# A graph transformer layer on one core: the graph layers' bias moves into the source rows, GpSimd's two passes over the results go, and 125-partition transfers are issued as 112 and 13

## The chip, the cores and the metric

The kernel runs on one core of a Trainium2 chip. The metric is the device time of one execution in microseconds, lower is better. The engines named are TensorE (PE, with its weight loads PEld), VectorE (DVE), ScalarE (ACT), GpSimd (POOL) and SyncE (SP), which here only issues transfers.

## The reference, cut to what matters

The whole layer is a graph part, a linear-attention part and a neuron feed-forward part over 1250 nodes of width 768. The change touches the graph part, three attention layers of four heads of 192 columns each, all fed by the same `x1`:

```python
def gat_conv(x, src, dst, W, a_src, a_dst, b):
    h = (x @ W).reshape(N, H, C)                      # N 1250, H 4, C 192
    as_n = (h * a_src).sum(-1)
    ad_n = (h * a_dst).sum(-1)
    e = jax.nn.leaky_relu(as_n[src] + ad_n[dst], 0.2)
    m = jax.ops.segment_max(e, dst, num_segments=N)
    p = jnp.exp(e - m[dst])
    s = jax.ops.segment_sum(p, dst, num_segments=N)
    alpha = p / (s[dst] + 1e-16)
    out = jax.ops.segment_sum(alpha[:, :, None] * h[src], dst, num_segments=N)
    return out.reshape(N, H * C) + b
x1 = jax.nn.relu(x @ W_ah + b_ah)
xs = [jax.nn.relu(gat_conv(x1, src, dst, W, a_s, a_d, b)) for W, a_s, a_d, b in layers]   # 3 layers
```

Every node has an edge to itself, so the weights `alpha` into a node sum to 1 (up to the 1e-16), and a bias added to each row of `h` gives the same sum as a bias added at the end.

## The kernel before, in words

The nodes are cut into 10 tiles of 125, so most tiles use 125 of the 128 partitions. The program is a row of blocks, each with an instruction stream for each engine and a barrier at its end: `front`, `mix`, `lift`, `graph`, `join`, and then the feed-forward part. Inside a block the streams are tied by semaphores alone, and the order in each stream is that of the code.

- `front` loads all of `x` (3750 KB) with one transfer of 125 partitions, normalizes it (DVE L109 is the first instruction that reads it) and computes the values of the linear attention. At its side SP zeroes two tables of 1250 x 1250 edge counts in memory (L182), 10 transfers of 1220.7 KB. The scatter of the edges into them follows in `mix`.
- `lift` computes `x1` transposed (PE L849), multiplies the layer weights with the attention vectors on DVE (L957, L959, twelve times each, input `li_w` and `li_arow`), gets the score rows from them (PE L857), turns the ten row tiles of the count table into a mask (SP L804 loads tile s into one of two buffers once tile s-2 is transposed, DVE L967 adds the identity, PE L868 transposes, DVE L972 writes the mask), finds each node's maximum on DVE (L989, 120 times), and beside that makes the source rows `h` of all 12 heads on PE (L888, 36 matmuls of 384 columns for each of 30 tiles). POOL splits `x1` for these (L835, L838).
- `graph` is the message passing. A head takes 10 steps, one for each source tile; a step is ACT L1101, DVE L1135, ACT L1119, DVE L1163 and 10 matmuls on PE (L1200, two records each, so x20), through a ring of 4 buffers. Before the first head, SP fetches `ub`, `vb` and `h` of head 0 (L1052 to L1054), then the whole count table in 5 pieces of 1220.7 KB (L1058), then the bias broadcast to 125 partitions (L1061), then head 1. DVE needs a new piece of the table every second step of head 0 (L1177). Later SP fetches head n+2 when PE is done with head n. A head's sums are taken from PSUM by ACT (L1109, after two steps of the next head), scaled by DVE (L1148, ten instructions), and then POOL adds the bias (L1081), takes the maximum with 0 (L1085), and sends the 937.5 KB to memory (L1088), where `join` reads them (L1246).

Of the kernel before, what the change touches and what calls it, by code (L numbers as in the profile page):

```python
# [732 lines left out]
def lift(nc, g):  # L733
# [3 lines left out]
    with ExitStack() as ctx:  # L737
# [45 lines left out]
        with nc.Block() as block:  # L783
            @block.sync
            def _(sp):
# [55 lines left out]
            def _(e):  # L841
# [100 lines left out]
            def _(e):  # L942
# [62 lines left out]
def graph(nc, g):  # L1005
# [16 lines left out]
    with ExitStack() as ctx:  # L1022
# [22 lines left out]
        a_ok, t_ok, e_ok, p_ok, mm, acc_out, node_ok, dve = (  # L1045
            sem(n) for n in ("a_ok", "t_ok", "e_ok", "p_ok", "mm", "acc_out", "node_ok", "dve"))

        with nc.Block() as block:
            @block.sync
            def _(sp):  # L1050
# [19 lines left out]
                sp.wait_ge(wo_in, 16)  # L1070

            @block.gpsimd
            def _(e):
# [1 line left out]
                nodes = g.node.rearrange("(t p) (i c) -> p t i c", p=T, c=GC)
                e.wait_ge(b_in, 48)
                with e.Fori(0, GI // 2) as i:
                    for p in range(2):
                        n = i * 2 + p
                        e.wait_ge(sc_ok, n + 1)  # L1080
# [1406 lines left out]
```

## Time and profile before

| | before |
|---|---|
| median of 3 runs | 3226.94 us (3220.97 to 3230.5) |
| the profiled execution, its own time | 3228.72 us |
| its span | 3227.2 us |
| mean granted clock of TensorE | 0.905 |
| PE busy | 2595.2 us (80%) |
| DVE busy | 1924.3 us (60%) |
| ACT busy | 1117.4 us (35%) |
| POOL busy | 851.9 us (26%) |
| mean transfer rate | 60 GB/s |

Busy time is the sum of an engine's instructions; instructions of one engine overlap a little at their ends. The clock is given as a share of 2.4 GHz, so 0.50 is 1.2 GHz. The DMA share is the mean busy share of the core's 16 transfer engines: 0.32 is five of them busy all the time, if the others do nothing. By blocks `front` takes about 177 us, `mix` to 745, `lift` to 1143, `graph` to 1750, and the rest is `join` and the feed-forward part.

### The profile page before, as it was taken

To read this page: it belongs to the slowest core of one execution; us is meant where nothing else is said; L and a number is where in the kernel's file an instruction comes from. 1 tells how busy PE (TensorE), PEld (TensorE's weight loads), DVE (VectorE), ACT (ScalarE), POOL (GpSimd) and SP (SyncE) were. 2 spreads that over 40 slices of the span, in tenths; PEclk is the share of its full clock that TensorE was granted. 3 is DMA by queue.
4 is the path that set the end of the run, shared out by engine and by line. 5 is a ranking of instruction groups with operands and counts; after the bars stand their busy time and mean duration, and the time that the engine had idled before them with its cause. 6 is when DMAs were issued, how large, how long until landed. Compare 5 with 4: busy or idle time off the path is not lost. (4 is left out here: it accounts for less than half of the span.)

```text
span 3227.2 us, 39825 instructions
## 1 busy us (share of the span) xinstructions
PE 2595.2 (80%) x14187; PEld 2235.9 (69%) x14187; DVE 1924.3 (60%) x3031; ACT 1117.4 (35%) x2133; POOL 851.9 (26%) x451
## 2 busy tenths in 40 slices
PE   2978888898696737888883897899698899889576
PEld 1757766785496736777883797444488898888576
DVE  4834444535589936989883323433387678668332
ACT  0124444420111125556662111111075567556021
POOL 2368888100054401333223000001112202210001
PEclk9989999999798968989986899899799999999788
DMA  4222222414232222222222332300100000001201
GB/s 138 96 52 11 11 11 11 78 34 156 84 106 88 71 105 90 73 73 73 79 81 82 115 110 88 118 18 15 28 19 18 18 0 18 18 0 42 85 27 59
DMA packets 179724, 193.77 MB, mean 60 GB/s; under 512 B 80400, under 2 KB 142982, under 8 KB 178377
## 3 DMA queue, kind: packets, MB, share of 16 engines
q1 hardware_dynamic: 84749, 147.29, 13.8%
q0 software_dynamic: 78944, 31.44, 5.8%
q10 hardware_dynamic: 15934, 13.88, 1.4%
q8 instruction: 44, 0.72, 0.1%
q14 instruction: 53, 0.43, 0.0%
HBM read 137.04 MB, written 61.31 MB: 61 GB/s over the span
## 5 line engine op out<-in xcount | busy, mean ns | idle before, releaser
L1200 PE MATMUL gr_acc<-gr_h,gr_ring 125*125 125x193 f32 x2400 | 435.3, 346 | 144.9 <-DVE gr_ring L1163 138.5
L1200 PEld LDWEIGHTS gr_acc<-gr_h,gr_ring 125*125 125x125 f32 x2400 | 423.6, 200 | 156.7 <-DVE gr_ring L1163 106.8
L1135 DVE SCALAR_TENSOR_TENSOR gr_ring<-gr_vb,as,gr_ring 125x1250 f32<-125x1250 f32 x120 | 225.7, 1882 | 67.0 <-ACT gr_ring L1101 67.0
L1974 ACT ACTIVATE at_A<-at_S,at_nmax 125x416 f32<-125x416 f32 x360 | 214.0, 611 | 66.6 <-DVE at_nmax L2013 66.6
L989 DVE CUSTOM_DVE_ANT_0 li_junk<-li_cnt,li_maskT 125x1250 f32<-125x1250 f32 x120 | 221.3, 1844 | 9.2 <-DMA li_cnt<-score_rows 5.5
L2020 DVE TENSOR_TENSOR at_pl<-at_S,at_ph 125x375 fp32r<-125x375 f32 x360 | 190.2, 583 | 60.6 <-ACT at_ph L1967 60.6
L1698 PE MATMUL ro_PR<-ro_basis,ro_stage 128*125 128x512 f32 x480 | 213.0, 594 | 0.0
L1163 DVE SCALAR_TENSOR_TENSOR gr_ring<-gr_ring,gr_cnt 125x1250 f32<-125x1250 f32 x120 | 210.8, 1757 | 0.0
L1101 ACT ACTIVATE gr_ring<-gr_ub,asad 125x1250 f32<-125x1250 f32 x120 | 160.7, 1340 | 109.5 <-PE gr_acc L1200 79.4
L2013 DVE TENSOR_REDUCE at_nmax<-at_S 125x1 f32<-125x1254 f32 x120 | 175.7, 1464 | 34.4 <-PE at_S L1873 24.9
L1119 ACT ACTIVATE gr_ring<-gr_ring 125x1250 f32<-125x1250 f32 x120 | 149.1, 1243 | 130.1 <-DVE gr_ring L1135 130.1
L1967 ACT ACTIVATE at_ph<-at_S 125x375 fp32r<-125x375 f32 x360 | 163.5, 521 | 65.8 <-PE at_S L1910 65.5
L1081 POOL TENSOR_TENSOR gr_node<-gr_node,gr_bias 125x1920 f32<-125x1920 f32 x12 | 78.2, 6516 | 407.5 <-DVE gr_node L1148 407.5
L352 POOL DMA_INDIRECT edge_table<-edge_add,edge_cell x80 | 166.7, 2084 | 42.2 <-issue 24.2
L352 POOL DMA_INDIRECT edge_table_odd<-edge_add,edge_cell x80 | 164.3, 2053 | 27.3 <-issue 27.3
L1872 PE MATMUL at_S<-at_kh,at_qq 128*125 128x418 f32 x360 | 150.8, 419 | 15.7 <-DVE at_kl L2007 8.4
L1698 PEld LDWEIGHTS ro_PR<-ro_basis,ro_stage 128*125 128x125 f32 x480 | 88.0, 190 | 100.5 <-issue 100.5
L1910 PE MATMUL at_S<-ident,at_A 125*125 125x125 f32 x1200 | 154.8, 274 | 3.1 <-ACT at_A L1974 3.1
L1910 PEld LDWEIGHTS at_S<-ident,at_A 125*125 125x125 f32 x1200 | 150.2, 188 | 9.2 <-ACT at_A L1974 8.1
L1353 DVE TENSOR_TENSOR jo_sl<-jo_TR,jo_sh 128x750 fp32r<-128x750 f32 x30 | 27.8, 939 | 179.4 <-ACT jo_sh L1334 179.4
L1873 PE MATMUL at_S<-at_kl,at_qq 128*125 128x418 f32 x360 | 132.8, 369 | 0.0
L1318 PE MATMUL jo_O<-jo_wh,jo_sh 128*125 128x384 f32 x360 | 125.2, 348 | 5.7 <-DVE jo_sl L1353 5.7
(385 smaller groups left out, 5999.9 us busy)
## 6 DMA issues: line engine op xcount, KB each, us to landing
gnn_h<-li_ho ACTq DMA_DIRECT2D x30, 375.0 KB
gr_h<-gnn_h SPq DMA_DIRECT2D x12, 937.5 KB
gnn_nodes<-gr_node POOLq DMA_DIRECT2D x12, 937.5 KB, 13.5
jo_node<-gnn_nodes SPq DMA_DIRECT2D x30, 375.0 KB
li_cnt<-score_rows SPq DMA_DIRECT2D x12, 610.4 KB
gr_ub<-score_uv SPq DMA_DIRECT2D x12, 610.4 KB
gr_vb<-score_uv SPq DMA_DIRECT2D x12, 610.4 KB
li_w<-in_L_gnn_W_dram SPq DMA_DIRECT2D x3, 2304.0 KB, 11.8
```

Of the source, the lines that this page charges most:

```text
L352: e.indirect_dma_start(out=tables[b % 2], out_offset=bass.IndirectOffsetOnAxis(ap=g.edge_cell[:, b:b + 1].bitcast(U32), axis=0), in_=g.edg ...
L989: seq.step(e.tensor_tensor_reduce(junk[:], srow[:, i % 2], maskT[:, d], 1.0, NEG, ALU.add, ALU.max, top[:, i % 2, d:d + 1]))
L1101: e.activation(ring[:, j % RING], ub[:, p], ACT.Identity, bias=g.asad[:, s, bass.ds(i * 2 + p, 1)]).then_inc(a_ok, 1)
L1135: e.scalar_tensor_tensor(out=ring[:, j % RING], in0=vb[:, j // NT], scalar=g.as02[:, j % NT, bass.ds(i * 2 + j // NT, 1)], in1=ring[:, j % ...
L1163: e.scalar_tensor_tensor(out=ring[:, j % RING], in0=ring[:, j % RING], scalar=1.0, in1=cnt[:, j % NT], op0=ALU.min, op1=ALU.mult).then_inc ...
L1200: ins = e.matmul(acc[0:T, d // 2, d % 2 * 256:d % 2 * 256 + HC], ring[:, j % RING, tile(d)], h[:, p, s], start=(s == 0 and d % 2 == 0), st ...
L1698: ins = e.matmul(PR[0:T, c].rearrange("p (n r) -> p n r", r=RANK), stage[:, p, k], basis[:, c * NPB:(c + 1) * NPB, k * RANK:(k + 1) * RANK ...
L1910: ins = e.transpose(S[0:T, u % 2, b, c * T:(c + 1) * T], A[:, u % 2, t * T:(t + 1) * T], g.ident[0:T, 0:T])
L1967: e.activation(*turned(ph, u, b), ACT.Copy).then_inc(at_a, 1)
L1974: e.activation(A[:, s % 2, b * CS:b * CS + n], S[0:T, s % 2, b, 0:n], ACT.Exp, bias=nmax[:, s % 2:s % 2 + 1], accum_out=part[:, s % SLOTS, ...
L2013: e.tensor_reduce(nmax[:, s % 2:s % 2 + 1], S[0:T, s % 2, :, 0:CW], AX.XY, ALU.max, negate=True).then_inc(max_ok, 1)
L2020: e.tensor_tensor(out, transposed, turned(ph, u, b)[0].bitcast(F32), ALU.subtract).then_inc(at_v, 1)
```

## The change

It has three parts.

1. A helper `load_rows` issues a transfer as two, partitions 0 to 111 and 112 to 124. It is used for `x`, for the zeroing of the two tables, for the ten count tiles in `lift` and for the five count pieces in `graph`. The fetches of `ub`, `vb` and `h`, the score rows in `lift` and all that is sent from 125 partitions stay single.
2. The bias goes into the rows of `h`. In `lift` three transfers bring it into 33 partitions each, DVE writes a high and a low part into partitions 0 and 32 of `bias_parts` (six copies and three subtractions of one partition, ahead of its first multiplication), and each group of 18 matmuls gets a 19th with `bias_ones` (64 x 125) and 384 columns of `bias_parts`.
3. In `graph` POOL's addition, maximum and transfer go. DVE L1148 gets the maximum with 0 as its second operation, and SP issues the transfer of the results. The 125-partition load of the bias goes too.

```diff
+def load_rows(e, out, in_, sem):
+
+    for rows in (slice(0, SPLIT), slice(SPLIT, T)):
+        e.dma_start(out[rows], in_[rows]).then_inc(sem, 16)
...
-                sp.dma_start(x[:], node_view(g.x)).then_inc(x_in, 16)
+                load_rows(sp, x[:], node_view(g.x), x_in)
...
-                        sp.dma_start(cells[q], zeros[:]).then_inc(g.table_sem, 16)
+                        load_rows(sp, cells[q], zeros[:], g.table_sem)
...
                 for i in range(GL):
+                    sp.dma_start(bias_raw[i], BIAS[i].partition_broadcast(33)).then_inc(bias_in, 16)
+                for i in range(GL):
                     for c in range(2):
...
-                    sp.dma_start(cnt[:, s % 2], g.table[s * T * N:(s + 1) * T * N].rearrange("(p n) o -> p (n o)", p=T)
-                                 ).then_inc(cnt_in[s % 2], 16)
+                    load_rows(sp, cnt[:, s % 2], g.table[s * T * N:(s + 1) * T * N].rearrange("(p n) o -> p (n o)", p=T), cnt_in[s % 2])
...
+                e.memset(bias_parts[:].bitcast(F32), 0.0).then_inc(bias_zero, 1)
+                e.memset(bias_ones[:].bitcast(F32), 1.0).then_inc(bias_zero, 1)
...
-                                        ins = e.matmul(bank[0:T, c * 512:c * 512 + HALF], x[:, p, k], y[:, k, c * HALF:(c + 1) * HALF],
-                                                       start=(k == 0 and x is xs and y is HIGH[l]), stop=(k == KT - 1 and x is xl))
+                                        e.matmul(bank[0:T, c * 512:c * 512 + HALF], x[:, p, k], y[:, k, c * HALF:(c + 1) * HALF],
+                                                 start=(k == 0 and x is xs and y is HIGH[l]), stop=False)
+                                ins = e.matmul(bank[0:T, c * 512:c * 512 + HALF], bias_ones[:],
+                                               bias_parts[:, layer, c * HALF:(c + 1) * HALF], start=False, stop=True)
...
-                    sp.dma_start(cnt[:, 2 * q:2 * q + 2], g.table[2 * q * T * N:2 * (q + 1) * T * N].rearrange(
-                        "(t p n) o -> p t (n o)", p=T, n=N)).then_inc(cnt_in[q], 16)
-                for i, b in enumerate((g.gnn_b0, g.gnn_b1, g.gnn_b2)):
-                    sp.dma_start(bias[:, i * D:(i + 1) * D], b.partition_broadcast(T)).then_inc(b_in, 16)
+                    load_rows(sp, cnt[:, 2 * q:2 * q + 2], g.table[2 * q * T * N:2 * (q + 1) * T * N].rearrange(
+                        "(t p n) o -> p t (n o)", p=T, n=N), cnt_in[q])
...
-                        ins = e.tensor_scalar(node[:, p, d], raw[:, d, 0:GC], rec[:, d:d + 1], None, ALU.mult)
+                        ins = e.tensor_scalar(node[:, p, d], raw[:, d, 0:GC], rec[:, d:d + 1], 0.0, ALU.mult, ALU.max)
```

On SP, one turn of the loop in `graph` that fetches the heads (half of it, for one of the two buffers) stood so; `gr_mm` is the count of PE's finished steps.

```order
L1052 ISA [waits gr_mm]
L1052 DMA gr_ub<-score_uv 125x1250
L1053 ISA
L1053 DMA gr_vb<-score_uv 125x1250
L1054 ISA
L1054 DMA gr_h<-gnn_h 125x10x192
```

In the changed kernel the same place reads so; `gr_sc_ok` is the count of heads that DVE has scaled.

```order
L1079 ISA [waits gr_mm]
L1079 DMA gr_ub<-score_uv 125x1250
L1080 ISA
L1080 DMA gr_vb<-score_uv 125x1250
L1081 ISA
L1081 DMA gr_h<-gnn_h 125x10x192
L1092 ISA [waits gr_sc_ok]
L1092 DMA gnn_nodes<-gr_node 125x10x192
```

A wait for DVE and one transfer have come in ahead of the next head's fetch; behind the loop two more such transfers stand behind the load of the output weights.

On DVE, `lift` now begins with these rows, where before the first of them was the multiplication into `li_prod`:

```order
L975 CAST li_bias_parts<-li_ho 1x768 [waits li_bias_zero,li_bias_in]
L976 CAST li_bias_parts<-li_ho 1x768
L975 CAST li_bias_parts<-li_ho 1x768
L976 CAST li_bias_parts<-li_ho 1x768
L975 CAST li_bias_parts<-li_junk 1x768
L976 CAST li_bias_parts<-li_junk 1x768
L979 TENSOR_TENSOR li_bias_parts<-li_ho,li_bias_parts 1x768 [waits li_bias_hi]
L979 TENSOR_TENSOR li_bias_parts<-li_ho,li_bias_parts 1x768
L979 TENSOR_TENSOR li_bias_parts<-li_junk,li_bias_parts 1x768
L986 TENSOR_TENSOR li_prod<-li_w,li_arow 128x2304 [waits li_ar_in0,li_w_in0]
```

Nine instructions on one partition stand ahead of the twelve multiplications and reductions, and wait for the three bias transfers.

## Rows read from the trace of the kernel before

**Rows 1.** Stretches: start:end, length, busy of PE, PEld, DVE, ACT, POOL, clock, share, GB/s

```profile
10.00:15.00 5.00, 0.00 (x0) 0.00 (x0) 0.00 (x0) 0.00 (x0) 1.32 (x2) 1.00 0.32 127
34.00:35.00 1.00, 0.00 (x0) 0.00 (x0) 0.00 (x0) 0.00 (x0) 0.00 (x0) 1.00 1.05 221
...
160.00:180.00 20.00, 15.38 (x78) 13.36 (x76) 9.06 (x40) 1.62 (x2) 5.10 (x8) 0.98 0.02 5
757.00:758.00 1.00, 1.00 (x4) 0.47 (x3) 0.00 (x0) 0.00 (x0) 0.00 (x0) 1.00 1.05 409
1344.00:1346.00 2.00, 1.55 (x10) 1.26 (x9) 2.00 (x3) 1.90 (x2) 2.00 (x1) 1.00 0.34 106
```

**Rows 2.** Timeline, start of `front`: start, length, engine, line, operation [idle before, releaser]

```profile
37.50 9.30 DVE L109 BATCH_NORM_STATS2 fr_stats<-fr_x 125x6 f32<-125x384 f32 x20 [37.50 <-DMA fr_x<-in_x_dram]
```

**Rows 3.** Timeline, end of `mix` and start of `lift`, DVE and PE

```profile
676.37 0.96 DVE L728 COPY mx_res<-mx_DD 125x768 f32<-125x768 f32 x1 [5.37 <-PE mx_DD L575]
...
764.67 2.56 DVE L957 TENSOR_TENSOR li_prod<-li_w,li_arow 128x2304 f32<-128x2304 f32 x1 [25.36 <-DMA li_arow<-in_L_gnn_a_src_dram]
...
826.83 0.49 DVE L967 TENSOR_TENSOR li_cnt<-li_cnt,ident 125x125 f32<-125x125 f32 x2
828.51 12.75 PE L857 MATMUL li_A<-li_x1T,li_watt 128*24 128x512 f32 x36 [1.48 <-ACT li_x1T L904]
```

**Rows 4.** Timeline of DVE in the mask loop of `lift`

```profile
849.95 0.29 DVE L967 TENSOR_TENSOR li_cnt<-li_cnt,ident 125x125 f32<-125x125 f32 x1 [5.78 <-DMA li_cnt<-edge_table]
...
860.03 0.29 DVE L967 TENSOR_TENSOR li_cnt<-li_cnt,ident 125x125 f32<-125x125 f32 x1 [3.67 <-DMA li_cnt<-edge_table]
```

**Rows 5.** Waits in `lift`: who waits for whom, us in total, times, longest

```profile
DVE li_cnt L967 <- DMA li_cnt<-edge_table: 20.2, 6, 5.8
...
PE li_A L895 <- DVE li_uv L1000: 26.2, 1, 26.2
```

**Rows 6.** Groups by form, the matmuls of the source rows in `lift`: busy, mean ns

```profile
L888 PE MATMUL li_B<-li_wlow,li_xs 128*125 128x384 f32 x180 | 60.5, 336 | 0.0
```

**Rows 7.** Timeline, head 0 of `graph` and the start of head 1

```profile
1173.89 0.49 DVE L1177 TENSOR_TENSOR gr_cnt<-gr_cnt,ident 125x125 f32<-125x125 f32 x2 [37.10 <-DMA gr_cnt<-edge_table]
...
1183.47 0.49 DVE L1177 TENSOR_TENSOR gr_cnt<-gr_cnt,ident 125x125 f32<-125x125 f32 x2 [4.85 <-DMA gr_cnt<-edge_table]
...
1178.89 5.49 PE L1200 MATMUL gr_acc<-gr_h,gr_ring 125*125 125x193 f32 x20 [39.78 <-DVE gr_ring L1163]
...
1230.78 1.34 ACT L1101 ACTIVATE gr_ring<-gr_ub,asad 125x1250 f32<-125x1250 f32 x1 [15.39 <-DMA gr_vb<-score_uv]
...
1242.07 16.60 PE L1200 MATMUL gr_acc<-gr_h,gr_ring 125*125 125x193 f32 x100 [0.58 <-ACT gr_raw L1109]
```

**Rows 8.** Timeline of one later head in `graph`, PE and POOL

```profile
1328.44 16.61 PE L1200 MATMUL gr_acc<-gr_h,gr_ring 125*125 125x193 f32 x100 [0.58 <-ACT gr_raw L1109]
1345.49 3.53 PE L1200 MATMUL gr_acc<-gr_h,gr_ring 125*125 125x193 f32 x20 [0.45 <-DVE gr_ring L1163]
1355.63 15.67 PE L1200 MATMUL gr_acc<-gr_h,gr_ring 125*125 125x193 f32 x80 [6.60 <-DVE gr_ring L1163]
1371.88 1.41 PE L1200 MATMUL gr_acc<-gr_h,gr_ring 125*125 125x193 f32 x7 [0.58 <-ACT gr_raw L1109]
...
1342.82 6.73 POOL L1081 TENSOR_TENSOR gr_node<-gr_node,gr_bias 125x1920 f32<-125x1920 f32 x1 [26.75 <-DVE gr_node L1148]
```

**Rows 9.** DVE's two lines of a step: duration in ns, min/median/max

```profile
L1135 DVE SCALAR_TENSOR_TENSOR gr_ring<-gr_vb,as,gr_ring x120: 1504/1517/5519, 1174.3 to 1706.1; 125x1250 f32<-125x1250 f32 x120
...
L1163 DVE SCALAR_TENSOR_TENSOR gr_ring<-gr_ring,gr_cnt x120: 1445/1453/4793, 1177.2 to 1708.9; 125x1250 f32<-125x1250 f32 x120
```

**Rows 10.** Timeline, end of `graph` and start of `join`, DVE and SP

```profile
1721.82 2.38 DVE L1148 TENSOR_SCALAR gr_node<-gr_raw,gr_rec 125x192 f32<-125x192 f32 x10
...
1750.28 0.66 SPq L1246 DMA_DIRECT2D jo_node<-gnn_nodes  x2
```

**Rows 11.** Waits of SP, end of `mix`

```profile
SPq L439 <- DMA mixer_out<-mx_res: 5.2, 1, 5.2
```

More of the change, by code:

```diff
@@ L89, in shared @@
     return [old] + [sb(*x) for x in later]
+SPLIT = 112
+def load_rows(e, out, in_, sem):
+    for rows in (slice(0, SPLIT), slice(SPLIT, T)):
+        e.dma_start(out[rows], in_[rows]).then_inc(sem, 16)
 def weight_view(w):
@@ L217, in _ @@
                 seq = Tally(e, dve)
-                e.wait_ge(x_in, 16)
+                e.wait_ge(x_in, 32)
                 norm_stats(e, seq, x, stats, mv, veps).then_inc(var_ok, 1)
@@ L765, in lift @@
         ho = sb("ho", [T, 2, D])
+        BP = 64
+        bias_parts = sb("bias_parts", [BP, GL, D], F32R)
+        bias_raw = (ho[0:33, 0], ho[0:33, 1], junk[0:33, 0:D])
+        bias_ones = sb("bias_ones", [BP, T], F32R)
+        bias_in, bias_zero, bias_hi, bias_ok = sem("bias_in"), sem("bias_zero"), sem("bias_hi"), sem("bias_ok")
+        BIAS = (g.gnn_b0, g.gnn_b1, g.gnn_b2)
         A, B, C = ps("A", [128, 3 * 512]), ps("B", [128, 3 * 512]), ps("C", [128, 2, 512])
@@ L874, in _ @@
                 e.wait_ge(mt_ok, NT)
+                e.wait_ge(bias_ok, GL)
                 e.sem_inc(h_mm, 1)
@@ L948, in low @@
                     e.tensor_tensor(wlow[:, l % 2], w[:, l % 2], HIGH[l][:].bitcast(F32), ALU.subtract).then_inc(wl_ok, 1)
+                e.wait_ge(bias_in, 16 * GL)
+                e.wait_ge(bias_zero, 2)
+                for i, raw in enumerate(bias_raw):
+                    e.tensor_copy(bias_parts[0:1, i], raw[0:1]).then_inc(bias_hi, 1)
+                    e.tensor_copy(bias_parts[32:33, i], raw[32:33]).then_inc(bias_hi, 1)
+                e.wait_ge(bias_hi, 2 * GL)
+                for i, raw in enumerate(bias_raw):
+                    e.tensor_tensor(bias_parts[32:33, i], raw[32:33], bias_parts[32:33, i].bitcast(F32), ALU.subtract).then_inc(bias_ok, 1)
                 for i in range(GL):
@@ L1030, in graph @@
         ring = sb("ring", [T, RING, N])
-        bias = sb("bias", [T, GI * GC])
         node = sb("node", [T, 2, NT, GC])
@@ L1037, in graph @@
         acc = ps("acc", [128, 5, 512])
-        cnt_in, b_in = [sem(f"cnt_in{q}") for q in range(NT // 2)], sem("b_in")
-        started = sem("started")
-        den_ok, rec_ok, sc_ok, bi_ok = sem("den_ok"), sem("rec_ok"), sem("sc_ok"), sem("bi_ok")
+        cnt_in = [sem(f"cnt_in{q}") for q in range(NT // 2)]
+        den_ok, rec_ok, sc_ok = sem("den_ok"), sem("rec_ok"), sem("sc_ok")
         uv_in = [sem("uv_in0"), sem("uv_in1")]
@@ L1044, in graph @@
         ones_ok, loop_ok = sem("ones_ok"), sem("loop_ok")
-        a_ok, t_ok, e_ok, p_ok, mm, acc_out, node_ok, dve = (
-            sem(n) for n in ("a_ok", "t_ok", "e_ok", "p_ok", "mm", "acc_out", "node_ok", "dve"))
+        a_ok, t_ok, e_ok, p_ok, mm, acc_out = (
+            sem(n) for n in ("a_ok", "t_ok", "e_ok", "p_ok", "mm", "acc_out"))
         with nc.Block() as block:
@@ L1057, in _, with send @@
                 for q in range(NT // 2):
[L1058 to L1061 removed]
+                    load_rows(sp, cnt[:, 2 * q:2 * q + 2], g.table[2 * q * T * N:2 * (q + 1) * T * N].rearrange(
+                        "(t p n) o -> p t (n o)", p=T, n=N), cnt_in[q])
                 fetch(1, 1)
+                nodes = g.node.rearrange("(t p) (i c) -> p t i c", p=T, c=GC)
+                def send(n, p):
+                    sp.wait_ge(sc_ok, n + 1)
+                    sp.dma_start(nodes[:, :, bass.ds(n, 1), :].rearrange("p t i c -> p t (i c)"), node[:, p]).then_inc(sent[p], 16)
                 with sp.Fori(0, GI // 2 - 1) as i:
@@ L1067, in _ @@
                         fetch(i * 2 + p + 2, p)
+                        send(i * 2 + p, p)
                 sp.dma_start(wo_raw[:].rearrange("p c k n -> p (c k) n"), weight_view(g.gnn_W_out)[:, 0:2 * KC]).then_inc(wo_in, 16)
+                for p in range(2):
+                    send(GI - 2 + p, p)
+                for s in sent:
+                    sp.wait_ge(s, 16 * GI // 2)
                 sp.wait_ge(wo_in, 16)
@@ L1074, in _ @@
                 e.memset(h[:, :, :, GC:HC], 1.0).then_inc(ones_ok, 1)
[L1075 to L1080, printed above, removed]
-                        e.tensor_tensor(node[:, p], node[:, p], bias[:, bass.ds(n * GC, GC)].unsqueeze(1).to_broadcast([T, NT, GC]),
-                                        ALU.add).then_inc(bi_ok, 1)
-                        e.wait_ge(bi_ok, n + 1)
-                        e.sem_inc(started, 1)
-                        e.tensor_scalar(node[:, p], node[:, p], 0.0, None, ALU.max).then_inc(node_ok, 1)
-                        e.wait_ge(node_ok, n + 1)
-                        e.sem_inc(started, 1)
-                        e.dma_start(nodes[:, :, bass.ds(n, 1), :].rearrange("p t i c -> p t (i c)"), node[:, p]).then_inc(sent[p], 16)
-                for s in sent:
-                    e.wait_ge(s, 16 * GI // 2)
             @block.scalar
@@ L1174, in loops @@
                     if q < NT // 2:
-                        e.wait_ge(cnt_in[q], 16)
+                        e.wait_ge(cnt_in[q], 32)
                         for s in (2 * q, 2 * q + 1):
@@ L2427, in graph_transformer_layer @@
     g.out = out
-    g.TABLE_ZERO = 2 * 16 * (NT // 2 + 1)
+    g.TABLE_ZERO = 2 * 16 * (NT + 1)
     scratch = lambda n, s: nc.dram_tensor(n, s, F32, kind="Internal").ap()
```

2 lines of the change are left out of this document (1 added, 1 removed).

## The prediction

> **What bounds the kernel now.** I read the stretches of the trace first. In most of the kernel TensorE is the engine that others wait for, so a gain has to be found where it stands still. Three such places lie in what the change touches, and two causes stand behind them.
>
> The first cause is the rate of transfers from or to 125 partitions. While `x` alone is loaded, the share is 0.32 and the rate 127 GB/s: five of sixteen transfer engines, always busy. In loads of 128 partitions the share is 1.05 and the rate 409 GB/s [rows 1]. Nothing runs until `x` is there, at 37.5 us [rows 2]. DVE waits 20.2 us for the count tiles in `lift` [rows 5]. In head 0 of `graph` DVE gets its first piece of the table at 1173.89 and the next 9.58 us later, and ACT then waits 15.39 us for the vectors of head 1, which are queued behind table and bias [rows 7].
>
> The second cause is POOL. In a later head the first five steps take PE 16.61 us, 3.32 each. Then POOL starts its addition at 1342.82, and PE waits 6.60 us for DVE and takes 15.67 us for the last four steps, where 13.3 would do. The head is 43.44 us long [rows 8]. DVE's two instructions of a step take 1.5 and 1.45 us in the median, and 5.5 and 4.8 at worst [rows 9]; each is slow once a head, while POOL works. The last four steps are slow for a part of them: I read this as the lower of TensorE's two clock levels, reached while it stood still.
>
> **The change, part by part.** The profiled execution took 3228.7 us; the sum is made against that.
>
> *Load of x.* It has 3.84 MB: 9.4 us at 409 GB/s, 17.4 at 221, which is what sixteen engines gave at 34 us in `front` [rows 1]. With some 3 us of start and landing, DVE begins between 13.4 and 21.4 us instead of 37.5. I take 16.5, in the middle: **-21** (-16 to -24). All of `front` hangs on DVE's first instruction. The other loads (`src`, `dst`, the 2.36 MB of weights) are queued behind `x` and come earlier too. Zeroing the tables is hidden: at 160 to 180 us the rate is 5 GB/s while PE still works [rows 1], so it was done before the block's end, and it now gets faster.
>
> *Count tiles in `lift`.* A tile of 0.625 MB takes 4.9 us at 127 GB/s and 1.6 at the higher rate, 3.3 us less. Two buffers take turns, so each pair of tiles holds one such load (849.95 to 860.03, 10.1 us a pair [rows 4]). Four pairs give 13.2; in two of them a subtraction of DVE covers some of the load already, which takes about 2 off: **-11** (nothing to the 20.2 of the wait [rows 5]).
>
> *Bias on DVE in `lift`.* Six copies of 768 elements: a copy of this length took 0.96 us [rows 3]; ten scalings of 192 elements took 2.38 us, 0.24 each, so four of them, 0.95, are the same [rows 10]. A subtraction with two inputs is taken at 0.94 too. Less small overlaps, nine are 7 to 8.5 us. They wait for the three bias transfers, which land where the first `li_arow` did, at 764.67 [rows 3] (0.3 MB more at 409 GB/s, under 1 us). DVE's chain to 826.83 moves by 7.5, and had 1.7 us to spare against PE's L857 at 828.51 [rows 3]: **+6** (0 to +7). The bound of nothing would hold if one-partition instructions cost next to nothing.
>
> *The 60 added matmuls.* At 0.336 us each at most [rows 6] they are 20 us on PE. PE waits 26.2 us for DVE at the end of `lift` [rows 5], and before that for DVE's third low part, so they are hidden: 0, or up to 20 if that cover were gone. POOL's two memsets fall into its idle time: 0.
>
> *Head 0 of `graph`.* The fetch of head 0 stays on five engines and stays ahead of the table. The first piece takes 1.25 MB / 409 = 3.1 us instead of 9.6 after it, so DVE starts 6.5 earlier, at 1167.4, and PE 5.0 later [rows 7], at 1172.4. From then on pieces come every 3.1 us against 6.6 for two steps. The first step takes 5.49 at the lower clock [rows 7], nine take 29.9, handing over takes 0.8: head 1 starts at 1208.6 instead of 1242.07. The vectors of head 1 are issued behind the table: the head's own fetch ends at 1173.89 - 9.6 = 1164.3, the table takes 15.5 and the vectors 9.6, which is 1189, in time. **-33.5** (-25 to -36).
>
> *Heads 1 to 11.* Without POOL, a head is 16.61 + 0.45 + 16.6 + 0.14 + 0.58 = 34.4 us, with the two short waits for DVE and ACT of [rows 8] left in. DVE has 10 x 2.8 + 2.9 = 31 us of work in it, close below. 43.44 - 34.4 = 9.0, times 11: **-99.5**. The nearest other reading is that only the 6.60 us stall goes and the clock does not stay up: -72.6.
>
> *DVE's added maximum* is the second operation of an instruction that has one: 0 (at worst the 2.38 us twelve times over again, of which each head would hide most).
>
> *SP's new wait.* Behind `gr_sc_ok` stands the next head's fetch, for which ACT would wait. DVE has scaled a head some 14 us after PE has left it (PE begins the next at 1328.44, POOL gets it at 1342.82 [rows 8]); the next fetch is due 34 us after the one before. The fetch has 2.21 MB, some 19 us at 127 and 106 GB/s, and the results 0.96 MB, 9.1 us at the 106 of a five-engine transfer in short rows [rows 1]: 28 us of 34. 0.
>
> *End of `graph`.* From the last scaling's end, 1724.20, to `join` it is 26.1 us [rows 10], with POOL's two passes and its transfer. Now a transfer of 9.1 us follows at once, and about 2.7 us to start and land (a wait of 5.2 for 0.39 MB [rows 11], of which 3 are flow): 11.8. **-14** (-10 to -16).
>
> The sum: -21 - 11 + 6 - 33.5 - 99.5 - 14 = -173.0, and 3228.7 - 173.0 = 3055.7. The profiled execution is 1.8 above the median of the runs, so 3054.
>
> The Trainium skill has a rule on the first cause (DMA: Bandwidth & Descriptors, Why a DMA increments its semaphore by 16 and not by 1): a transfer runs on the largest number up to 16 that divides its outermost sizes, so 125 gives 5, 112 gives 16 and 13 gives 13. Row and rule agree on 125; the 13 no row here shows, and if it held, the sum stands.
>
> **The rivals.**
>
> A. *Two transfers serialize, and the split buys nothing.* For it: SP issues both on one queue. Against it: 128 partitions do get the share 1.05 [rows 1]. Then the terms for `x` and the count tiles are 0, and head 0 gains only the 8.9 us of the bias loads (1.15 MB at 130 GB/s) that stood ahead of head 1: 3228.7 + 6 - 9 - 99.5 - 14 = 3112. The Trainium skill says as much of two transfers to disjoint halves of the partitions (DMA: Bandwidth & Descriptors, Rules for kernel authors): don't bother, they share the same engines. 0.07.
>
> B. *The 13 partitions go through one engine.* At 26 GB/s (130 / 5), their 0.4 MB of `x` take 15.4 us behind 8.3 of that engine's own part, so `x` lands at 27: -10.5. A count tile takes 3.9 instead of 4.9: -4. A table piece comes every 7.8 us: -25. With the rest: 3228.7 - 10.5 - 4 + 6 - 25 - 99.5 - 14 = 3082. 0.12.
>
> C. *The clock does not stay up, or DVE becomes the bound,* since its 31 us lie close under PE's 34: heads gain 6.6 instead of 9.0, which gives 3082 as well. Against it: PE runs five steps in a row at 3.32 already. 0.10.
>
> D. *Slower: the results choke the fetches.* Both now share five engines. The head is then as long as both transfers. Over 11 heads this eats all other gains (73.5 us) once a head exceeds 43.4 + 6.7 = 50 us, that is once the results take over 31 us, 31 GB/s. At 25 GB/s they take 38 and the head 57: 3228.7 - 73.5 + 11 x 13.6 = 3305. Against it: rows as short as these ran at 106 GB/s in the fetch of `h` [rows 1]. 0.02.
>
> E. Something else, such as DVE's nine instructions or the added matmuls costing far more, with a time still below before: 0.07.
>
> **How the numbers follow.** The forecast has 0.62, its own range is 3040 to 3070. The range for 8 in 10 reaches over B and C to 3092, and down to 3036 by the low ends of the loads; A and D lie outside. About 0.3%, 10 us, is what a measurement of this kernel can tell from no change. All cases but D are faster by more: 0.97 faster, 0.01 same, 0.02 slower.
>
> **What would show it.** DVE's first instruction on `x` at about 16.5 us with a share near 1 before it (27 by B, 37 by A). DVE's wait for count tiles in `lift` at about half. DVE's first multiplication in `lift` about 7 us later against the block's start. A second count piece in `graph` about 3 us after the first, with nobody waiting for it. No L1135 or L1163 instruction far above 1.6 us, heads 34.4 us apart, clock 1.00 in them. `join` 12 us after the last scaling. I would be most wrong if a head came out at 37 us or more: 11 times that difference is the largest term.

## The result, and the profile after

The changed kernel takes **3060.65 us** (median of 4 runs, 3058.37 to 3069.23) against 3225.18 for the kernel before beside it: ratio **0.9494, 95% interval 0.947 to 0.9518**. The forecast was 3054, with 3036 to 3092 as its range. A second visit to a chip gave the same ratio, 0.9494 (0.9478 to 0.9509), and 3063.89 us. The profiled execution took 3069.23 us, span 3067.7, clock 0.927, and against its own span of 3227.2 the gain is 159.5 us where the sum had 173.0. By blocks `front` gave 14.5 us, `mix` 0, `lift` 0, `graph` 146.0, and the rest gave back about 1.

Line numbers are those of the changed kernel. They are 9 higher than before up to `mix`, and 15 to 29 higher from `lift` on.

Start of `front` (stretches with the columns of [rows 1], then DVE's first row):

```profile
2.00:5.00 3.00, 0.00 (x0) 0.00 (x0) 0.00 (x0) 0.27 (x1) 2.85 (x5) 1.00 0.98 248
...
16.00:21.00 5.00, 0.00 (x0) 0.00 (x0) 0.00 (x0) 0.00 (x0) 0.00 (x0) 1.00 1.04 99
```

```profile
22.58 1.94 DVE L118 BATCH_NORM_STATS2 fr_stats<-fr_x 125x6 f32<-125x384 f32 x4 [22.58 <-DMA fr_x<-in_x_dram]
```

The share is 1 from the start, as forecast, but the rate is 248 GB/s and at the end 99, not the 409 of [rows 1]. DVE starts at 22.58 instead of 37.50 [rows 2]; in the eight profiles of kernels with this load in two it starts between 22.58 and 23.66.

`lift`, whose block starts at 730.90 (before 745.24): DVE and PE up to the mask, then two stretches of PE's long group:

```profile
753.93 0.55 DVE L975 CAST li_bias_parts<-li_ho 1x768 fp32r<-1x768 f32 x1 [28.92 <-DMA li_junk<-in_L_gnn_b_dram]
...
760.13 2.56 DVE L986 TENSOR_TENSOR li_prod<-li_w,li_arow 128x2304 f32<-128x2304 f32 x1
```

```profile
822.56 15.54 PE L875 MATMUL li_A<-li_x1T,li_watt 128*24 128x512 f32 x36 [9.43 <-DVE li_watt L988]
```

```profile
822.60:829.00 6.40, 6.40 (x9) 1.31 (x10) 0.43 (x2) 0.00 (x0) 0.00 (x0) 0.56 0.00 0
829.00:839.00 10.00, 10.00 (x36) 3.63 (x35) 0.00 (x0) 0.85 (x1) 0.00 (x0) 1.00 0.00 0
```

```profile
DVE li_cnt L996 <- DMA li_cnt<-edge_table: 8.2, 4, 3.3
PE li_A L916 <- DVE li_uv L1029: 19.4, 1, 19.4
```

Against the block's start the first multiplication comes 9.8 us later than in [rows 3]. PE, which waited 1.48 us there, waits 9.43, comes back at a granted clock of 0.56, which is mostly the lower level (0.50, 1.2 GHz), and takes 15.54 us instead of 12.75. The count tiles then cost DVE 8.2 us of waits instead of 20.2 [rows 5]. The wait of PE at the end shrank from 26.2 to 19.4 us, which is where the 60 added matmuls lie.

Head 0 of `graph` (block from 1128.79), then a later head, then DVE's two lines of a step with min/median/max in ns:

```profile
1158.18 0.49 DVE L1197 TENSOR_TENSOR gr_cnt<-gr_cnt,ident 125x125 f32<-125x125 f32 x2 [35.56 <-DMA gr_cnt<-edge_table]
...
1163.93 0.49 DVE L1197 TENSOR_TENSOR gr_cnt<-gr_cnt,ident 125x125 f32<-125x125 f32 x2 [1.02 <-DMA gr_cnt<-edge_table]
```

```profile
1163.15 34.38 PE L1220 MATMUL gr_acc<-gr_h,gr_ring 125*125 125x193 f32 x200 [38.22 <-DVE gr_ring L1183]
...
1300.60 16.61 PE L1220 MATMUL gr_acc<-gr_h,gr_ring 125*125 125x193 f32 x100 [0.58 <-ACT gr_raw L1129]
1317.66 16.60 PE L1220 MATMUL gr_acc<-gr_h,gr_ring 125*125 125x193 f32 x100 [0.45 <-DVE gr_ring L1183]
```

```profile
L1155 DVE SCALAR_TENSOR_TENSOR gr_ring<-gr_vb,as,gr_ring x120: 1504/1516/1523, 1158.6 to 1562.4; 125x1250 f32<-125x1250 f32 x120
...
L1183 DVE SCALAR_TENSOR_TENSOR gr_ring<-gr_ring,gr_cnt x120: 1445/1453/1461, 1161.4 to 1565.2; 125x1250 f32<-125x1250 f32 x120
```

```profile
1198.00:1560.00 362.00, 351.80 (x2119) 345.52 (x2120) 328.14 (x344) 282.92 (x267) 0.00 (x0) 1.00 0.28 96
```

The first piece is there 29.4 us after the block's start, before it was 31.0. The second comes 5.75 us behind the first (9.58 in [rows 7], 3.1 forecast), and PE runs head 0 without a wait. In later heads the stall of [rows 8] is gone, the slowest of 120 instructions is 7 to 8 ns above the median instead of 3 to 4 us [rows 9], and the clock stays at 1.00. SP's fetches are 34.2 us apart, before 43.5. End of `graph`:

```profile
1576.06 2.38 DVE L1168 TENSOR_SCALAR gr_node<-gr_raw,gr_rec 125x192 f32<-125x192 f32 x10
1578.46 0.28 SPq L1092 DMA_DIRECT2D gnn_nodes<-gr_node  x1
1590.07 0.68 SPq L1266 DMA_DIRECT2D jo_node<-gnn_nodes  x2
```

From the last scaling's end, 1578.44, to `join` it is 11.6 us, before 26.1 [rows 10].

### The profile page after: what moved, and what is told of

Its sections match the earlier page's. It is cut to its first block and busy times, and to the rows that moved or that the text cites. A ratio compares the mean times of both kernels' runs of the same rounds, so it can differ in the third digit from the quotient of the medians.

```text
span 3067.7 us, 39905 instructions
## 1 busy us (share of the span) xinstructions
PE 2592.6 (85%) x14247; PEld 2210.0 (72%) x14247; DVE 1849.5 (60%) x3040; ACT 1116.9 (36%) x2133; POOL 686.8 (22%) x417
## 5 line engine op out<-in xcount | busy, mean ns | idle before, releaser
L1220 PE MATMUL gr_acc<-gr_h,gr_ring 125*125 125x193 f32 x2400 | 399.7, 329 | 48.9 <-DVE gr_ring L1183 42.5
L1220 PEld LDWEIGHTS gr_acc<-gr_h,gr_ring 125*125 125x125 f32 x2400 | 392.8, 188 | 55.9 <-issue 38.7
L1155 DVE SCALAR_TENSOR_TENSOR gr_ring<-gr_vb,as,gr_ring 125x1250 f32<-125x1250 f32 x120 | 181.9, 1517 | 33.9 <-ACT gr_ring L1121 33.1
L1183 DVE SCALAR_TENSOR_TENSOR gr_ring<-gr_ring,gr_cnt 125x1250 f32<-125x1250 f32 x120 | 174.3, 1453 | 0.0
L1892 PE MATMUL at_S<-at_kh,at_qq 128*125 128x418 f32 x360 | 150.7, 419 | 15.7 <-DVE at_kl L2027 8.4
L1338 PE MATMUL jo_O<-jo_wh,jo_sl 128*125 128x384 f32 x360 | 122.7, 341 | 0.0
```

The costliest lines, as they stand in the source:

```text
L1155: e.scalar_tensor_tensor(out=ring[:, j % RING], in0=vb[:, j // NT], scalar=g.as02[:, j % NT, bass.ds(i * 2 + j // NT, 1)], in1=ring[:, j % ...
L1183: e.scalar_tensor_tensor(out=ring[:, j % RING], in0=ring[:, j % RING], scalar=1.0, in1=cnt[:, j % NT], op0=ALU.min, op1=ALU.mult).then_inc ...
L1220: ins = e.matmul(acc[0:T, d // 2, d % 2 * 256:d % 2 * 256 + HC], ring[:, j % RING, tile(d)], h[:, p, s], start=(s == 0 and d % 2 == 0), st ...
L1338: ins = e.matmul(O[0:T, p, hf, 0:HALF], x[:, u % 2, k], w[:, c * KT + k, hf * HALF:(hf + 1) * HALF], start=(c == 0 and k == 0 and x is sh ...
```

## The experiments

Theory: three gains add up, faster loads of 125 partitions, POOL off DVE's back, and a shorter end; and three terms were mis-sized. The rivals are those of the prediction, above all that the split buys nothing (A) or that the 13 partitions crawl through one engine (B).

**e1_split_only.** The kernel before, with `load_rows` alone.

```diff
-                sp.dma_start(x[:], node_view(g.x)).then_inc(x_in, 16)
+                load_rows(sp, x[:], node_view(g.x), x_in)
```

> The kernel before with part 1 alone: the loads of x, of the zeroed tables and of the count tiles as 112 and 13 partitions. My theory (13 partitions are spread over many engines, and the two transfers add up): front -14.5 us, mask loop of lift -10.8, and head 0 of graph about -27, since the bias loads of 1.15 MB still stand ahead of the vectors of head 1; the later heads stay at 43.4 us and the end at 26 us. That gives 3225 - 52 = 3173 us. Rival A (two transfers serialize, nothing gained): 3225. Rival B (13 partitions on one engine): 3225 - 10.5 - 4 - 25 = 3186, and the first count piece of a pair comes 7.8 us behind the other.

Measured: **3181.07 us, ratio 0.9859 (0.9843 to 0.9876)**. A is out. `front` and `mix` together are 15.9 us shorter, `lift` 11.5, later heads stay at 43.5 us. Head 0 (block start to the fetch of head 2) is 79.8 us against 98.7: 18.9 instead of 27. The bias transfers, whose cost the expectation had too small, were the miss. ACT's first row of head 1 and PE's wait behind it show it:

```profile
1184.75 1.34 ACT L1109 ACTIVATE gr_ring<-gr_ub,asad 125x1250 f32<-125x1250 f32 x1 [10.77 <-DMA gr_vb<-score_uv]
...
1189.07 6.11 PE L1208 MATMUL gr_acc<-gr_h,gr_ring 125*125 125x193 f32 x20 [7.80 <-DVE gr_ring L1171]
```

With the table fast, the vectors behind the bias are what comes late: ACT gets them 69.2 us after the block's start, in the changed kernel, which has no bias transfer here, 59.2.

**e2_no_split.** The changed kernel, with one transfer in `load_rows`.

```diff
-    for rows in (slice(0, SPLIT), slice(SPLIT, T)):
-        e.dma_start(out[rows], in_[rows]).then_inc(sem, 16)
+    e.dma_start(out, in_).then_inc(sem, 32)
```

> The changed kernel with every such load as one transfer of 125 partitions again, all else as changed. My theory: the split's three gains come back as costs, x +14.5 us, mask loop +10.8, head 0 of graph about +21 (90 us instead of 69); later heads stay at 34.2 us and the end at 11.6 us: 3061 + 46 = 3107 us. If the faster heads needed the split too (because a faster load is needed to keep them fed), later heads would be above 34.2 us and the time above 3120. If the split did nothing: 3061.

Measured: **3108.75 us, ratio 0.964 (0.9624 to 0.9656)**, within 2 us of my theory: the first DVE instruction at 37.07, `lift` 8.5 us longer than in the changed kernel, head 0 88.0 us, later heads 34.2. The stages cost less than expected, though (`front` 11.2 us instead of 14.5, `lift` 8.5 instead of 10.8, head 0 19.1 instead of 21): the two profiled executions are only 37.8 us apart, the medians 48.1, as that of the changed kernel lies 8.6 above its median. So the heads' gain needs no split. The split alone gives 44.6 us, all else alone 116.9, both 164.5: nearly a plain sum.

**e3_bias_late.** The changed kernel, with the bias transfers behind the first two attention vectors and DVE's nine instructions in the second turn of the mask loop.

```diff
-                for i in range(GL):
-                    sp.dma_start(bias_raw[i], BIAS[i].partition_broadcast(33)).then_inc(bias_in, 16)
...
+                    if i == 0:
+                        for j in range(GL):
+                            sp.dma_start(bias_raw[j], BIAS[j].partition_broadcast(33)).then_inc(bias_in, 16)
...
                 for s in range(NT + 1):
+                    if s == 1:
+                        e.wait_ge(bias_in, 16 * GL)
```

> The changed kernel with the three bias transfers issued behind the first pair of attention vectors, and DVE's nine bias instructions moved into the second turn of the mask loop of lift, where DVE waits for TensorE. My theory: DVE's chain to PE is as long as before the change again, PE's wait of 9.4 us ahead of its first mask-side matmuls and its lower clock behind it go away, so the first mask comes some 97 us after the block's start instead of 108.5, and the 6 us of bias work disappear in DVE's wait: -10 to -11 us, 3050. Rival: the mask loop is then bound by DVE, the nine instructions come back in full (6 us) and only the 3.6 us of the late landing and part of the clock are won: -4 us, 3057. Rival: bias work was not what delayed the mask: 3061.

Measured: **3054.25 us, ratio 0.9471 (0.9455 to 0.9486)**, 6 to 10 below the changed kernel's two medians; `lift` is 387.0 us against 397.9 and 396.9, so 10 to 11 shorter, as expected. PE waits 1.48 us and takes 12.75 again, and behind the nine instructions DVE still waits for PE's transposes:

```profile
814.73 12.75 PE L876 MATMUL li_A<-li_x1T,li_watt 128*24 128x512 f32 x36 [1.48 <-ACT li_x1T L926]
```

```profile
820.66 0.94 DVE L998 TENSOR_TENSOR li_bias_parts<-li_junk,li_bias_parts 1x768 fp32r<-1x768 f32 x1
828.80 1.59 DVE L1003 TENSOR_SCALAR li_maskT<-li_B 125x500 bf16<-125x500 f32 x3 [7.21 <-PE li_B L887]
```

**e8_no_bias.** The changed kernel with no bias in message passing, so its results are not the layer's. Beside the matmuls shown here, it leaves out the bias transfers, DVE's nine instructions and PE's wait for them.

```diff
-                                ins = e.matmul(bank[0:T, c * 512:c * 512 + HALF], bias_ones[:],
-                                               bias_parts[:, layer, c * HALF:(c + 1) * HALF], start=False, stop=True)
```

> The changed kernel without any bias in message passing: no bias transfers, no work of DVE on it, and none of the 60 added matmuls. My theory: lift is 10.9 us shorter than in the changed kernel (387.0), just as with the late bias, so the late bias leaves nothing of its cost and the added matmuls cost nothing: 3050 to 3054 us. Rival: the matmuls cost their own time (60 x 0.17 us of TensorE's rate = 10 us, or part of it) and lift gets down to 377 to 383, and the time to 3044 to 3050.

Measured: **3053.33 us, ratio 0.9464 (0.9447 to 0.948)**, `lift` 386.2 us. That is the late bias again within 1 us: the 60 matmuls are hidden, and PE's wait for DVE at the end of `lift` is 26.7 us without them, 19.4 with them (in the changed kernel and with the late bias alike).

**e4_relu_pool.** The changed kernel, with the maximum back on POOL, one pass a head, and SP's transfer of the results behind that pass.

```diff
+                        e.tensor_scalar(node[:, p], node[:, p], 0.0, None, ALU.max).then_inc(relu_ok, 1)
...
-                        ins = e.tensor_scalar(node[:, p, d], raw[:, d, 0:GC], rec[:, d:d + 1], 0.0, ALU.mult, ALU.max)
+                        ins = e.tensor_scalar(node[:, p, d], raw[:, d, 0:GC], rec[:, d:d + 1], None, ALU.mult)
```

> The changed kernel with the maximum with zero back on POOL as one pass of 6.0 us a head; SP sends the result behind it, DVE scales without the maximum, and nothing else runs on POOL. My theory: a pass on POOL stretches the one DVE instruction that is issued beside it until the pass ends, so one instruction a head (not two) takes about 5 us, PE waits some 3 us for DVE instead of 6.6, and a head takes 37 to 38 us (34.2 without POOL, 43.4 with two passes): 11 x 3.3 = 36 us more than the changed kernel, 3097. If the head's other 2.4 us of before came from TensorE's lower clock after any wait of some us, the head is nearer 39.5 and the time 3120. Rival (only the two-input addition of POOL stalls DVE, or it was POOL's issue of transfers): heads stay at 34.2 us, 3061.

Measured: **3106.51 us, ratio 0.9635 (0.9616 to 0.9655)**. One head, DVE, POOL and PE:

```profile
1323.45 1.51 DVE L1162 SCALAR_TENSOR_TENSOR gr_ring<-gr_vb,as,gr_ring 125x1250 f32<-125x1250 f32 x1
1324.88 1.45 DVE L1190 SCALAR_TENSOR_TENSOR gr_ring<-gr_ring,gr_cnt 125x1250 f32<-125x1250 f32 x1
1326.25 4.78 DVE L1162 SCALAR_TENSOR_TENSOR gr_ring<-gr_vb,as,gr_ring 125x1250 f32<-125x1250 f32 x1
```

```profile
1323.72 7.50 POOL L1117 TENSOR_SCALAR gr_node<-gr_node 125x1920 f32<-125x1920 f32 x1 [29.53 <-DVE gr_node L1175]
...
1614.26 5.03 POOL L1117 TENSOR_SCALAR gr_node<-gr_node 125x1920 f32<-125x1920 f32 x1 [19.70 <-DVE gr_node L1175]
```

```profile
1369.48 14.91 PE L1227 MATMUL gr_acc<-gr_h,gr_ring 125*125 125x193 f32 x80 [2.53 <-DVE gr_ring L1190]
...
1408.09 13.34 PE L1227 MATMUL gr_acc<-gr_h,gr_ring 125*125 125x193 f32 x80 [2.53 <-DVE gr_ring L1190]
```

Each head has one slow instruction of DVE, and it ends at 1331.03, where POOL's pass ends (1331.22). The pass takes 7.50 us beside DVE and 5.03 alone in the last head: both lose. The two instructions of DVE that overlap the first 2.5 us of the pass run at full speed (1.51 and 1.45 us), the third takes 4.78, so POOL seems to lose first and DVE then. The Trainium skill has a cause for it (SBUF — State Buffer, SBUF: two separate sides): the two share one port pair when DVE has two inputs in SBUF and POOL reads there, and whoever starts holds it for the whole instruction. The order in these rows agrees. That the loser blocks fully they do not show: held back to the end of the pass, a DVE instruction of 1.51 us should have ended about 1.5 us behind it (an estimate), and this one ended 0.19 ahead. PE's wait is 2.53 us; in some heads the last steps take 13.34 us, a head 37.0, in others 14.91, a head 38.6. A wait of 2.5 us costs the clock sometimes, the 6.6 us before [rows 8] cost it in the head shown, and the mean clock over the heads was 0.91. The time is 9 us above what I had expected: 5.3 of it is the last head's pass, which stands alone at the end of `graph` (16.9 us from the last scaling to `join` instead of 11.6) and which I had left out, some 2 are those slower heads, and the rest is within what head 0 varies by (68.9 and 71.1 us in the two profiles of the changed kernel). POOL's addition and its issue of the transfer were not put back alone, so how the rest of the 9.2 us a head divides between them is not shown.

**m_dma and m_dma2.** Transfers alone, no part of the layer.

> No part of the layer: transfers alone, each waited for, four times each, of the shapes in this kernel (x of 125, 112, 13, 120, 5, 64, 96 and 29 partitions, pairs of 112 and 13 and of 96 and 29, the weight of 128, the biases to 33 and 125 partitions, table tiles, results), ahead of them the start of the changed kernel: x in two and the weight behind it. My theory: x to 125 partitions takes 31 us or so (127 GB/s), to 112 about 10, to 13 about 3 to 4 (thirteen engines), a pair about 12; the pair with the weight 18 to 20 us. Rival B: the 13 partitions go through one engine at 26 GB/s and take 15 us or more. Rival A: 112 takes as long as 125. The first pair, cold, tells whether its 20 us in the changed kernel lie in a first touch of the data (then later pairs are faster) or in the split itself (then all are alike).

Issues of the first (start, length): x to 125 partitions, 112, 13, 120 (L57 to L63), the pair of 112 and 13 (L75, L76), and 96 with 29 (L78, L79). L65 and L81 only end what stands ahead of them:

```profile
28.33 0.28 SPq L57 DMA_DIRECT2D x_tile<-in_x_dram  x1
60.31 0.31 SPq L59 DMA_DIRECT2D x_tile<-in_x_dram  x1
76.98 0.31 SPq L61 DMA_DIRECT2D x_tile<-in_x_dram  x1
83.24 0.33 SPq L63 DMA_DIRECT2D x_tile<-in_x_dram  x1
104.41 0.26 SPq L65 DMA_DIRECT2D x_tile<-in_x_dram  x1
...
183.08 0.32 SPq L75 DMA_DIRECT2D x_tile<-in_x_dram  x1
183.44 0.58 SPq L76 DMA_DIRECT2D x_tile<-in_x_dram  x1
...
202.91 0.31 SPq L78 DMA_DIRECT2D x_tile<-in_x_dram  x1
203.27 0.42 SPq L79 DMA_DIRECT2D x_tile<-in_x_dram  x1
252.94 0.31 SPq L81 DMA_DIRECT2D x_tile<-in_x_dram  x1
```

From issue to next issue: 125 partitions 32.0 us, 112 partitions 16.7 (15.1 to 15.8 later), 13 partitions 6.3, the pair 19.8, 120 partitions 21.2, and 96 with 29 partitions 50.0. The 29 alone take 36.5 us at 26 GB/s and a share of 0.06, one engine. The 13 run at 84 GB/s and a share of 0.68 in mid-flow, about eleven engines' worth. So B is wrong for 13 and right for 29; that it is thirteen engines, which would be a share of 0.81, the rows do not show. The pair with the weight behind it took 27.6 us cold and 27.0 to 27.2 warm: the first touch costs little. My sizes for 112 (10) and 13 (3 to 4) were both too small. Rates in mid-flow (the columns are those of [rows 1], with POOL as the only engine), x to 112, to 13 and to 64 partitions, the weight to 128, x to 29:

```profile
62.00:74.00 12.00, 0.00 (x0) 1.00 1.02 253
79.00:82.00 3.00, 0.00 (x0) 1.00 0.68 84
112.00:120.00 8.00, 0.00 (x0) 1.00 0.99 213
176.00:182.00 6.00, 0.00 (x0) 1.00 0.96 364
140.00:172.00 32.00, 0.00 (x0) 1.00 0.06 26
```

> Transfers alone again, each waited for, four times each, no part of the layer: x and the weight to 112 partitions, six tiles of x to 112, x with its ten rows of a partition side by side, source and tile exchanged, the weight to 120, 125, 13, 16 and 5 partitions, one node tile to 125 in one and in two, and a store with a load behind it, in one and in two. In the run before, x to 112 partitions ran at some 253 GB/s and the weight to 128 at 364, with all sixteen engines busy in both. Theory 1 (the layout of the source in memory sets the rate: rows of x that are 125 rows apart): the weight to 112 partitions keeps some 360 GB/s (6 to 7.5 us in all) and x with its rows side by side is as fast. Theory 2 (the partitions of the destination set it: seven of them for each engine instead of eight): the weight to 112 falls to 250 GB/s too (about 10 us), whatever the source. For a node tile in two: 3.9 us instead of 5, and store with load behind it 6 instead of 9.

The weight to 112 partitions (L62), to 128 (L64), and six tiles of x into the tile of the weight (L72), each up to the next row:

```profile
68.94 0.31 SPq L62 DMA_DIRECT2D wv_tile<-in_L_mix_Wv_dram  x1
79.25 0.40 SPq L64 DMA_DIRECT2D wv_tile<-in_L_mix_Wv_dram  x1
87.61 0.33 SPq L66 DMA_DIRECT2D x_tile<-in_x_dram  x1
...
118.30 0.33 SPq L72 DMA_DIRECT2D wv_tile<-in_x_dram  x1
127.75 0.33 SPq L74 DMA_DIRECT2D wv_tile<-in_L_mix_Wv_dram  x1
```

The weight takes 10.3 us to 112 partitions (9.7 to 10.1 later) and 8.4 to 128, though that is more data; x in the same shape takes 9.4 to 10.5, and with its rows side by side x to 112 is hardly faster (14.9 to 15.7 against 15.2 to 16.2). Theory 2 holds against theory 1: the destination's partitions set the rate, not the source. The Trainium skill has a rule on the destination (SBUF — State Buffer, Door 1: The DMA port swizzle): 16 ports, picked by bits of the partition number, so partitions 112 to 124 reach 4 of them, an estimate of 109 GB/s by its 27.2 each. The 13 partitions of the weight (0.24 MB) took 4.1 us and one row of 16 partitions 1.85, which leaves an estimate of 106 GB/s, and the 13 partitions of x ran at 84 in mid-flow, so for the 13 the measurement roughly agrees. Partitions 0 to 111 reach all 16 ports by the same rule, and so do all 128, so it does not tell the 253 GB/s from the 364; why 112 partitions are slower stays open. A node tile took 5.2 us in one and 3.4 in two, a store with a load behind it 9.8 in one and 5.0 in two.

**e7_all.** The late bias, and `load_rows` for all fetches and results of `graph`, `join`'s node tiles, and the tail's residual loads and output stores.

```diff
-                        sp.dma_start(g.out[bass.ds(n * T, T), :], res[:, p]).then_inc(sent[p], 16)
-                        sp.dma_start(xt[:, p], g.xj[bass.ds((n + 2) * T, T), :]).then_inc(in_[p], 16)
+                        load_rows(sp, g.out[bass.ds(n * T, T), :], res[:, p], sent[p])
+                        load_rows(sp, xt[:, p], g.xj[bass.ds((n + 2) * T, T), :], in_[p])
```

> The late bias (run before) and, beyond it, 112 and 13 partitions in further transfers: all fetches and the results of graph, the node tiles of join, and in the tail the residual's loads and the output's stores. My theory: graph's first transfers land some 11 us sooner and its last result 5 us sooner, the heads stay at 34.2 us; join's first tiles save a few us; in the tail, where DVE waits 10 us for each of eight residual tiles that stand behind an output store on five engines, each wait shrinks by about 3 us, 25 in all. Sum 3054 - 16 - 5 - 25 = 3008 us (2995 to 3025). Rival: twice as many transfers of few rows cost SP and the queue more than the engines give, heads or tail tiles get longer, and the time is no better than 3054.

Measured: **3006.73 us, ratio 0.932 (0.9303 to 0.9336)**, the fastest here. Against e3_bias_late `graph` is 15.5 us shorter (446.0), `join` 2.6, the tail 29.1. A tile of the tail took 13.2 us in the mean and takes 9.9. The changed kernel, whose tail is that of e3_bias_late:

```profile
2961.71 0.96 DVE L2328 TENSOR_TENSOR ta_xt<-ta_xt,ta_x 125x768 f32<-125x768 f32 x1 [9.47 <-DMA ta_xt<-residual]
...
2974.79 0.96 DVE L2328 TENSOR_TENSOR ta_xt<-ta_xt,ta_x 125x768 f32<-125x768 f32 x1 [9.67 <-DMA ta_xt<-residual]
```

And e7_all, where DVE now waits for PE too:

```profile
2935.36 0.96 DVE L2330 TENSOR_TENSOR ta_xt<-ta_xt,ta_x 125x768 f32<-125x768 f32 x1 [4.50 <-DMA ta_xt<-residual]
...
2939.12 0.96 DVE L2339 TENSOR_TENSOR ta_res<-ta_O,ta_xt 125x768 f32<-125x768 f32 x1 [1.82 <-PE ta_O L2212]
...
2945.43 0.96 DVE L2330 TENSOR_TENSOR ta_xt<-ta_xt,ta_x 125x768 f32<-125x768 f32 x1 [4.76 <-DMA ta_xt<-residual]
```

**e9_load_first.** e7_all with the tail's load ahead of the store, by swapping the last two lines of that diff.

> The kernel with all further transfers in two (3007 us), with the residual's load issued ahead of the output's store in the tail instead of behind it. There DVE still waits 4.7 us a tile for the residual. My theory: that wait is off the path by now, since behind it DVE waits 1.6 to 1.8 us more for TensorE's last product of the tile; the tiles stay 9.8 us apart, and the time stays 3007 us within 3. Rival: the load lands some 1.5 us sooner, and the tiles come that much closer: 8 x 1.5 = 12 us less, 2995.

Measured: **3010.54 us, ratio 0.9328 (0.9313 to 0.9344)**, 3.8 us above e7_all, a hair more than the 3 of the theory, with overlapping runs (3004.5 to 3013.8 against 3005.2 to 3007.6): no gain. The wait for the residual fell by 1.4 us a tile in the mean and the wait for PE behind it rose by as much (in the rows shown from 4.76 to 3.16, and from 1.82 to 3.23):

```profile
2945.66 0.96 DVE L2330 TENSOR_TENSOR ta_xt<-ta_xt,ta_x 125x768 f32<-125x768 f32 x1 [3.16 <-DMA ta_xt<-residual]
...
2950.85 0.96 DVE L2339 TENSOR_TENSOR ta_res<-ta_O,ta_xt 125x768 f32<-125x768 f32 x1 [3.23 <-PE ta_O L2212]
```

**after_again.** The changed kernel, unedited.

> The changed kernel once more, unedited, for a second set of times and a second profile. It has four runs so far, of which the profiled one, 3069, lies 8 to 11 us above the others. My theory: 3060 us, with the same stages as in its first profile (lift 397.9, graph 461.3 us, heads 34.2 us apart), the 8 to 11 us spread over front, attention and tail. Rival: the first profile showed a stage of this kernel that is really shorter, lift above all; then lift or graph differs by over 3 us.

Measured: **3063.89 us**, `lift` 396.9, `graph` 463.4, of which head 0 has 71.1 instead of 68.9, and heads of 34.2. So a stage can differ by some 2 us between two profiles of one kernel. The profiled execution was again the longest of its four (3067.91). Why it is, stays open.

## Why the prediction was right, and where it was not

The two causes held, and the time lay in the range, 7 us above the forecast; but the terms for the load of `x` and for the bias in `lift` came out outside their own bounds, and the rate of a fast transfer was wrong throughout. The number came out well because 99.5 of the 173 us hang on the heads, which were right. Between the two profiled executions the sum was 13.5 us too good (more than the 7, mostly because the profiled execution of the changed kernel lies 8.6 above its median): 6.5 in `front`, 5.2 in `lift`, 0.9 in `graph`, where head 0 lost 3.7 and the heads and the end gave 2.8 back, and 0.9 in blocks that the change does not touch. Step by step:

- **Load of x**: forecast -21 (-16 to -24), measured -14.9 at DVE's first instruction. The step that failed took the rate from a transfer of 128 partitions (409 GB/s), or from a stretch at the end of the load in which others ran beside it (221), and counted the two parts as one. 112 partitions run at 253 GB/s, and the 13 add some 4 us behind them (m_dma). It was outside its own bounds.
- **Bias on DVE in `lift`**: forecast +6 (0 to +7), measured +11.2 up to the first mask. The work of DVE was 6.2 us, less than the 7.5 in the sum. The transfers landed 3.6 us later against the block's start than the vectors before, where I had under 1 from their bytes: each takes 2.0 to 2.2 us alone (m_dma). PE's longer wait cost 2.8 us of clock, which I had not counted here at all. This term too was outside its bounds. e3_bias_late took all of it back.
- **Head 0 of `graph`**: forecast -33.5, measured -29.8. The first piece of the table was the miss. It was to be there 24.5 us after the block's start and came at 29.4, hardly earlier than the 31.0 before, and so PE began at 34.4 instead of 29.5. From there on nothing was lost: the second piece came after 5.75 us, not 3.1, but below the 6.6 that two steps take, and PE needed 34.4 us for the head and no wait where the sum had 36.2. The vectors of head 1 came at 59.2 us, not at 46, and ACT waited 1.06 us for them, which PE did not feel.
- **Count tiles**: forecast -11. The mask loop went from 48.9 to 38.1 us, -10.8. That it fits is luck in part: the sum had four waits shrink by 3.3 us at 409 GB/s, less 2 for cover, and the rate was too high here as well. In the trace all six waits shrank, by 1.5 to 2.6 us each, 12.0 in all.
- **Added matmuls**: forecast 0, and 0 by e8_no_bias.
- **Heads 1 to 11**: forecast 34.4 us each, measured 34.2. Of the 9.2 us a head, 6.6 are the stall and 2.3 the clock (15.67 us for the last four steps in [rows 8], 13.34 at full clock in e4_relu_pool; mean 0.91 before, 1.00 after). One pass of POOL costs 2.5 us of wait in each head and 1.6 of clock in some. Rival C is out.
- **SP's new wait**: forecast 0. Fetches stayed 34.2 us apart at a mean share of 0.28, so rival D is out.
- **End of `graph`**: forecast 11.8 us, measured 11.6. The 2.7 us to start and land are more than the 5.2 - 3 = 2.2 that [rows 11] give, which changes the term by 0.5.

The Trainium skill's advice not to bother with two transfers to disjoint halves of the partitions (DMA: Bandwidth & Descriptors, Rules for kernel authors) was rival A. What it says of serializing holds: the pair took 19.8 us, where 112 alone took 15 to 17 and 13 alone 6, each with a start and landing of its own. But the single transfer of 125 took 32.0 at a share of 0.32, five engines, where the 112 ran at 1.02, and that is the case in which the split pays.

## What to carry to other kernels

Look at the share of the transfer engines while a load is waited for. Where it is a third of full with nothing else moving, suspect the count of partitions: here 125 gave 0.32, and a split into 112 and a rest that still spreads (13, not 29) took over a third off the load (x 32.0 to 19.8 us, a node tile 5.2 to 3.4). Take its rate from a transfer to the same partitions, and follow who is next before cutting a wait again: in the tail, of the first 4.8 us off each wait 3.3 reached the tiles, of the next 1.4 nothing did. Small work that must go ahead of a tight chain costs more than its own time if it makes TensorE stand still, so put it where the engine waits anyway.

## What the runs showed of the hardware that I had not expected

- 120 partitions of x took 21.2 us, more than the pair of 112 and 13 (19.8), which is 4% more data: 198 GB/s at a share of 0.96, against 253 GB/s for the 112.
- A share of 1 is not a full rate: x to 64, 112 and the weight to 128 partitions moved 213, 253 and 364 GB/s, all at a share of 0.96 to 1.02.
- POOL's pass takes 5.03 us alone and 7.50 beside DVE, and DVE's instruction 4.78 instead of 1.51.
